# Third query projection with both weight halves in one stationary tile

## The chip, the cores and the metric

One NeuronCore of a Trainium2 chip runs the whole program. The metric is the device time of one execution in microseconds (us), as the median of several runs. A profiled execution of the same program gives the trace that all rows below come from.

## What is computed

The reference is a cross-attention layer over 64 batches of 256 positions of width 320, with 20 heads of width 16, 69 text keys and 8 image keys per batch. Cut to what matters:

```python
q = split_heads(hidden_states @ w_q)             # 256x320 @ 320x320
out = sdpa(q, text @ w_k, text @ w_v)
out += sdpa(q, ip_h @ w_k_ip, ip_h @ w_v_ip, mask=mask_ip)
out = out @ w_out + b_out + hidden_states
```

All of it is float32. The change touches `hidden_states @ w_q` alone.

## The kernel before

After a set-up of about 230 us, in which keys and values of all batches are projected and stored to DRAM, the kernel runs one step per batch. The steps are a software pipeline written out by hand: in step n TensorE (PE) projects the queries of batch n+2 (called e), finds the largest scores of batch n+1 (a), computes the scores of batch n (b), sums the heads of batch n-1 (c), and projects the output of batch n-2 (d). Each engine has its own list of the step's pieces (`step` in each block), and semaphores tie the lists together. The order on PE is: scores 0, heads 0, largest scores 0, **transposes of the attention output of d** (`attn_transpose`, L940 and L941), scores 1, heads 1, largest scores 1, output projection, and so on up to largest scores 4 (L876), the first third of the query projection, scores 6, heads 3, the transposes of the statistics (L883), and then the second and the third part of the query projection.

Float32 products are made from halves. A float32 value is written as hi + lo, both in a format that PE multiplies in one pass, and x·w is taken as hi·hi + hi·lo + lo·hi. For the contraction length 320 = 128 + 128 + 64, `split_product` issues eight products: hi x with hi w, hi x with lo w and lo x with hi w for each of the two full blocks, and two for the last 64 rows, where one tile (`xT2`) holds hi x in its rows 0 to 63 and lo x in its rows 64 to 127, so that one product does hi·hi and lo·hi at once. `project(b, m)` (L854 is the helper's product line) does this for m = 0, 1, 2: 128, 128 and 64 query columns, into the PSUM tiles ps_a, ps_b and ps_a. ScalarE (ACT) then rounds each 64 rows to the hi half (`q_hi`, L1084), and VectorE (DVE) writes the rest, PSUM minus hi, as the lo half into rows 64 to 127 of the same tile (`q_lo`, L1353). The last `q_lo` of a batch raises the semaphore `s_qlo` ("qT_ready") to five for that batch, which says that ps_a is free again.

`attn_transpose` of the next step writes ps_a, so it waits for that fifth count:

```python
if A:
    pe.wait_ge(s_qlo, at(b, QUADS, 4 * QUADS))
```

On DVE a step ends with: the largest scores 4 (L1363 and L1366), L1371, the two `q_lo` of m = 0, the head normalisation `norm(1)` (L1402 and L1406), the two `q_lo` of m = 1, the one `q_lo` of m = 2; the next step begins with the largest scores 0. Steps 2 to 8 also carry leftover set-up work on ACT and DVE (`tail_hi`, and `tail_lo`, L1209) between the two.

Of the kernel before, what the change touches and what calls it, by code (L numbers as in the profile page):

```python
# [5 lines left out]
fp32 = mybir.dt.float32  # L6
f32r = mybir.dt.float32r
fp16 = mybir.dt.float16
ALU = mybir.AluOpType
# [4 lines left out]
P = 128  # L14
B, S, D, C = 64, 256, 320, 512
# [23 lines left out]
QD = 4 * DH  # L39
# [93 lines left out]
def at(i, per, c):  # L133

    reg, off, step = i
    return per * off + c if reg is None else reg * (per * step) + (per * off + c)
# [9 lines left out]
def xattn_kernel(nc, x, ctx, bbox, w_q, w_k, w_v, w_k_ip, w_v_ip, w_out, b_out,  # L146
# [6 lines left out]
    with ctx_stack:  # L153
        def sb(name, shape, dt, stack=ctx_stack):
            return stack.enter_context(nc.sbuf_tensor(name, shape, dt))

        def sem(name):
            return ctx_stack.enter_context(nc.semaphore(name))
# [3 lines left out]
        grid = sb("grid", [P, 4], fp32)  # L162
        own_rows = sb("own_rows", [P, TILES, SLOTS * (SLOT - 2)], fp16)
        wq = [sb(f"wq_{n}", [P, 3, D], f32r) for n in ("hi", "lo")]
        wo = [sb(f"wo_{n}", [P, 3, D], f32r) for n in ("hi", "lo")]
        mask = sb("mask", [P, NT, NB * NIP], fp32)
        values = [sb(f"values{q}", [P, VCOLS], fp16) for q in range(2)]
# [362 lines left out]
        with ExitStack() as st:  # L530
# [5 lines left out]
            xT = [sb(f"xT_{n}", [P, 2, S], f32r, st) for n in ("hi", "lo")]  # L536
            xT2 = sb("xT2", [P, S], f32r, st)
            q_hl = [sb(f"q_hi_lo{q}", [P, QUADS, S], f32r, st) for q in range(2)]
# [11 lines left out]
            ps_a = st.enter_context(nc.psum_tensor("ps_a", [P, 512], fp32))  # L550
            ps_b = st.enter_context(nc.psum_tensor("ps_b", [P, 512], fp32))
# [12 lines left out]
            s_xlo = sem("xT_ready")  # L564
            s_q = sem("q_projected")
            s_qhi = sem("qT_hi_ready")
            s_qlo = sem("qT_ready")
# [19 lines left out]
            s_ye = sem("y_evacuated")  # L587
            s_xk = [sem(f"residual_loaded{q}") for q in range(2)]
            s_z = sem("stats_zeroed")

            def sched(eng, step):
                for b in range(-2, NB + 2):
                    step(eng, (None, b, 1), b)
# [10 lines left out]
            def third(b):  # L604

                return b[1] % 3
# [15 lines left out]
            with nc.Block() as block:  # L622
# [145 lines left out]
                def _(pe):  # L768
# [59 lines left out]
                    mm = nc.tensor.matmul  # L828
# [15 lines left out]
                    def split_product(ps, hi, lo, third_hi, third_lo, w, cols, swap, made, count):  # L844


                        terms = [(a(k), w[n][:, k, cols]) for a, n in ((hi, 0), (hi, 1), (lo, 0)) for k in range(2)]
                        terms += [(third_hi, w[0][:, 2, cols]), (third_lo, w[1][:, 2, cols])]
                        for n, (a, ww) in enumerate(terms):
                            if n == 0:  # L850
                                pe.wait_ge(made, count - 1)
                            if n == 6:
                                pe.wait_ge(made, count)
                            last = mm(ps, ww if swap else a, a if swap else ww, start=n == 0, stop=n == len(terms) - 1)  # L854
                        return last

                    def project(b, m):
                        if m == 2:

                            pe.wait_ge(s_qlo, at(b, QUADS, 2))  # L860
                        if m == 1:
                            pe.wait_ge(s_xlo, at(b, 2, 2))
                        ps = (ps_a, ps_b, ps_a)[m]
                        split_product(ps[0:KW[m], 0:S], lambda k: xT[0][:, k, :], lambda k: xT[1][:, k, :], xT2[:, :], xT2[:, :],
                                      wq, slice(m * P, m * P + KW[m]), True,
                                      s_xlo, at(b, 2, 2)).then_inc(s_q, 1)
# [306 lines left out]
                def _(dve):  # L1173
                    n_setup = [0]

                    def then(ins):

                        n_setup[0] += 1
                        ins.then_inc(s_setup, 1)
                        dve.wait_ge(s_setup, n_setup[0])  # L1180
# [71 lines left out]
                    def split_main(a, raw):  # L1252
                        then(nc.vector.tensor_copy(a[0][:], raw[:]))
                        then(nc.vector.tensor_tensor(a[1][:], raw[:], a[0][:].bitcast(fp32), ALU.subtract))

                    def split_out(raw):

                        then(nc.vector.tensor_copy(wo[0][:, 0:2, :], raw[:, 0:2, :]))
                        nc.vector.tensor_tensor(wo[1][:, 0:2, :], raw[:, 0:2, :], wo[0][:, 0:2, :].bitcast(fp32), ALU.subtract)
                        nc.vector.tensor_copy(wo[0][0:64, 2, :], raw[0:64, 2, :])  # L1260
                        then(nc.vector.tensor_copy(wo[1][64:P, 2, :], raw[64:P, 2, :]))
                        then(nc.vector.tensor_tensor(wo[0][64:P, 2, :], raw[64:P, 2, :], wo[1][64:P, 2, :].bitcast(fp32), ALU.subtract))
                        nc.vector.memset(wo[1][0:64, 2, :].bitcast(fp32), 0.0)
                        then(nc.vector.tensor_copy(bias_hl[0].bitcast(f32r), bias[:]))
                        then(nc.vector.tensor_tensor(bias_hl[1], bias[:], bias_hl[0], ALU.subtract))
                        nc.vector.tensor_copy(wo[1][0:1, 2, :], bias_hl[0][0:1, :])
                        then(nc.vector.tensor_copy(wo[1][32:33, 2, :], bias_hl[1][32:33, :]))
# [14 lines left out]
                    def prepare_main(i):  # L1282
                        n_z = 3 * 2 * QUADS * REG // 4
                        if i < 4:
                            nc.vector.memset(space[QD:P, i * n_z:(i + 1) * n_z].bitcast(fp32), 0.0).then_inc(s_zero, 1)
                        if i == 4:
                            dve.wait_ge(s_w2, 16 * (8 + 3))
                            split_main(wq, raw_q)
                        if i == 5:
                            split_out(raw_o)  # L1290
                        if i in (6, 7):
                            make_mask(i - 6)
                        if i == 6:
                            dve.wait_ge(s_ones, 16)
                            nc.vector.tensor_copy(values[0][:], raw_c[:, 0:VCOLS]).then_inc(s_rawc, 1)
                        if i == 7:
                            nc.vector.tensor_copy(values[1][:], raw_c[:, 0:VCOLS]).then_inc(s_rawc, 1)
                        if i == 8:
                            nc.vector.tensor_copy(
                                own_rows[:].rearrange("p t (n c) -> p (t n) c", n=SLOTS),  # L1300
                                raw_c[:, 0:VCOLS].rearrange("p (n c) -> p n c", c=SLOT)[:, :, 2:SLOT]).then_inc(s_rawc, 1)
                        if i == 11:
                            dve.wait_ge(s_sel, 16)
                            dve.wait_ge(s_zero, 4)
                            for n in range(3):
                                last = nc.vector.tensor_copy(keys[64:P, n, 1, :, :],
                                                             raw_c[64:P, 0:QUADS * REG].rearrange("p (q c) -> p q c", q=QUADS))
                            last.then_inc(s_selu, 1)
                        if i == 12:
                            nc.vector.memset(stats[:], 0.0).then_inc(s_z, 1)  # L1310
                            dve.wait_ge(s_z, 1)
                            nc.vector.memset(stats[:, :, R_ONE:R_ONE + 1], SHIFT).then_inc(s_z, 1)
                            dve.wait_ge(s_z, 2)
# [35 lines left out]
                    def q_lo(e, m):  # L1349
                        ps = (ps_a, ps_b, ps_a)[m]  # L1350
                        for o in range(KW[m] // QD):
                            dve.wait_ge(s_qhi, at(e, QUADS, 2 * m + o + 1))
                            nc.vector.tensor_tensor(q_hl[third(e)][QD:P, 2 * m + o, :], ps[o * QD:(o + 1) * QD, 0:S],  # L1353
                                                    q_hl[third(e)][0:QD, 2 * m + o, :].bitcast(fp32), ALU.subtract).then_inc(s_qlo, 1)

                    def maxima(a, h4):
                        dve.wait_ge(s_mps, at(a, QUADS, h4 + 1))
# [209 lines left out]
```

## Time and profile before

| | us |
|---|---|
| median of 3 runs | 1208.27 (1206.83 to 1210.84) |
| the profiled execution's own time | 1210.46 |
| its span, first to last instruction | 1208.6 |

| engine | busy, us | share of the span |
|---|---|---|
| PE, products | 1141.8 | 94% |
| PE, weight loads | 1109.6 | 92% |
| DVE | 999.3 | 83% |
| ACT | 898.3 | 74% |
| POOL | 855.6 | 71% |

The mean granted TensorE clock is 0.982 of full speed. Busy times are sums over one execution; PE products overlap each other, so their starts, not their durations, tell how long a piece takes. A row of the timeline begins with the start and the duration in us; "x2" means two instructions merged, and a bracket gives the engine's idle time just before and what ended it.

### The profile page before, as it was taken

To read this page: it belongs to the slowest core of one execution; us is meant where nothing else is said; L and a number is where in the kernel's file an instruction comes from. 1 tells how busy PE (TensorE), PEld (TensorE's weight loads), DVE (VectorE), ACT (ScalarE), POOL (GpSimd) and SP (SyncE) were. 2 spreads that over 40 slices of the span, in tenths; PEclk is the share of its full clock that TensorE was granted. 3 is DMA by queue.
4 is the path that set the end of the run, shared out by engine and by line. 5 is a ranking of instruction groups with operands and counts; after the bars stand their busy time and mean duration, and the time that the engine had idled before them with its cause. 6 is when DMAs were issued, how large, how long until landed. Compare 5 with 4: busy or idle time off the path is not lost.

```text
span 1208.6 us, 34030 instructions
## 1 busy us (share of the span) xinstructions
PE 1141.8 (94%) x12734; PEld 1109.6 (92%) x12734; DVE 999.3 (83%) x1937; ACT 898.3 (74%) x1923; POOL 855.6 (71%) x996
## 2 busy tenths in 40 slices
PE   6999899498988999999999999999999999999995
PEld 5899899388988999999999999999999999999994
DVE  5699987488888888888888888888888888888872
ACT  2344344278877888888888888888888888888882
POOL 0143241067766888888888888888888888888895
PEclk9999999799999999999999999999999999999998
DMA  6299797744454555554555555555555555555431
GB/s 181 62 192 211 143 203 146 130 94 110 95 109 105 116 115 117 126 115 115 117 121 119 122 119 120 123 119 117 116 116 116 118 122 116 115 121 120 111 84 45
DMA packets 341747, 146.93 MB, mean 122 GB/s; under 512 B 280784, under 2 KB 332944, under 8 KB 340304
## 3 DMA queue, kind: packets, MB, share of 16 engines
q1 hardware_dynamic: 338896, 137.40, 51.9%
q0 software_dynamic: 2688, 7.34, 1.8%
q8 instruction: 103, 1.69, 0.6%
q14 instruction: 60, 0.49, 0.1%
HBM read 83.79 MB, written 39.90 MB: 102 GB/s over the span
## 4 chain that ended last, share of the span: by engine, by line
PE 81%; DVE 7%; issue 2%; ACT 2%; SPq 2%; POOL 2%; DMA 0%; POOLq 0%; DVEq 0%; ACTq 0%
PE ps_a L854 16%; PE ps_o L925 12%; PE ps_b L854 11%; PE ps_s L895 9%; PE ps_s L901 9%; PE ps_m L876 9%; PE ps_k L209 4%; PE ps_v L209 2%; PE ps_a L840 2%; PE ps_a L940 2%; DVE k_stage L1192 1%; PE ps_m L883 1%; PE ps_b L841 1%; PE ps_b L941 1%; SPq L635 1%
## 5 line engine op out<-in xcount | busy, mean ns | idle before, releaser
L1505 POOL TENSOR_TENSOR prob_lo<-prob,prob_hi 128x512 f16<-128x512 f32 (+1 forms) x448 | 542.6, 1222 | 152.1 <-ACT prob_hi L1135 152.0
L1134 ACT ACTIVATE prob<-ps_s 128x512 f32<-128x512 f32 (+1 forms) x448 | 257.3, 574 | 38.9 <-PE ps_s L901 34.2
L895 PE MATMUL ps_s<-q_hi_lo,keys 128*128 128x256 f32 x960 | 246.9, 296 | 11.2 <-DMA q_hi_extra<-q_hi_lo 10.1
L1135 ACT ACTIVATE prob_hi<-ps_s 128x512 f16<-128x512 f32 (+1 forms) x448 | 257.0, 574 | 0.0
L901 PE MATMUL ps_s<-q_hi_extra,keys 128*128 128x256 f32 x960 | 234.9, 282 | 0.3 <-ACT q_hi_extra L1088 0.3
L1366 DVE TENSOR_REDUCE stats<-ps_m 128x8 f32<-128x552 f32 x320 | 231.0, 722 | 0.0
L925 PE MATMUL ps_o<-values,prob_hi 128*128 128x68 f16 (+7 forms) x3584 | 200.4, 192 | 1.6 <-DVE heads L1406 1.5
L925 PE MATMUL ps_o<-values,prob_lo 128*128 128x68 f16 (+3 forms) x1792 | 190.4, 192 | 0.0
L925 PEld LDWEIGHTS ps_o<-values,prob_hi 128*128 128x128 f16 x3584 | 174.3, 97 | 13.1 <-issue 1.6
L895 PEld LDWEIGHTS ps_s<-q_hi_lo,keys 128*128 128x128 f32 x960 | 173.4, 191 | 11.9 <-DMA q_hi_extra<-q_hi_lo 10.4
L876 PE MATMUL ps_m<-keys,q_hi_lo 128*128 128x308 f32 x640 | 160.6, 333 | 16.6 <-DVE stats L1366 14.6
L901 PEld LDWEIGHTS ps_s<-q_hi_extra,keys 128*128 128x128 f32 x960 | 174.3, 191 | 0.5 <-ACT q_hi_extra L1088 0.5
L925 PEld LDWEIGHTS ps_o<-values,prob_lo 128*128 128x128 f16 x1792 | 166.1, 97 | 0.0
L1513 POOL TENSOR_TENSOR attn<-heads 128x320 f32<-128x320 f32 x128 | 111.5, 871 | 25.3 <-DVE heads L1406 25.3
L196 POOL DMA_DIRECT2D ctx_in<-in_ctx_dram x56 | 31.7, 574 | 128.9 <-DVE context_sums L1243 128.9
L1363 DVE TENSOR_TENSOR ip_masked<-ps_m,stats 128x64 f32<-128x64 f32 x320 | 70.6, 221 | 63.2 <-PE ps_m L876 60.8
L1406 DVE TENSOR_TENSOR heads<-ps_o,inv 128x640 f32<-128x640 f32 x128 | 105.6, 825 | 13.2
L876 PEld LDWEIGHTS ps_m<-keys,q_hi_lo 128*128 128x128 f32 x640 | 97.8, 191 | 19.3 <-issue 17.1
L1499 POOL TENSOR_TENSOR y<-y,x_keep 128x320 f32<-128x320 f32 x128 | 110.4, 884 | 4.4 <-ACT y L1127 4.4
L1432 DVE TENSOR_TENSOR values<-raw_v,own_rows 128x2080 f16<-128x2080 f16 x64 | 99.0, 1547 | 0.0
L1353 DVE TENSOR_TENSOR q_hi_lo<-ps_a,q_hi_lo 64x256 fp32r<-64x256 f32 x192 | 80.9, 421 | 9.2 <-ACT q_hi_lo L1084 0.9
L1084 ACT CAST q_hi_lo<-ps_a 64x256 fp32r<-64x256 f32 x192 | 70.4, 367 | 22.5 <-PE ps_a L854 7.3
(188 smaller groups left out, 2881.9 us busy)
## 6 DMA issues: line engine op xcount, KB each, us to landing
x_in<-in_x_dram SPq DMA_DIRECT2D x64, 320.0 KB, 3.0
q_hi_extra<-q_hi_lo SPq DMA_DIRECT2D x64, 320.0 KB, 3.3
x_keep<-in_x_dram SPq DMA_DIRECT2D x64, 320.0 KB, 3.5
out_dram<-y SPq DMA_DIRECT2D x128, 160.0 KB, 1.8
k_scratch<-k_stage SPq DMA_DIRECT2D x16, 770.0 KB, 6.0
keys<-k_scratch SPq DMA_DIRECT2D x256, 48.1 KB, 2.2
ctx_in<-in_ctx_dram POOLq DMA_DIRECT2D x56, 128.0 KB, 5.8
keys<-k_scratch SPq DMA_DIRECT2D x256, 24.1 KB, 2.2
```

What stands on the lines that cost most here:

```text
L854: last = mm(ps, ww if swap else a, a if swap else ww, start=n == 0, stop=n == len(terms) - 1)
L876: last = mm(ps_m[:, t, 0:QUAD], q_hl[third(b)][:, h4, t * P:(t + 1) * P], keys[:, third(b), 0, h4, KOFF:KOFF + QUAD], start=True, stop=True)
L895: mm(ps, keys[:, n, 0, quad, c:c + P], q_hl[n][:, quad, :], start=i == 0, stop=False)
L901: last = mm(ps, keys[:, n, 1, quad, c:c + P], q_ex[q][:, quad, :], start=False, stop=i == len(QPARTS[t]) - 1)
L925: last = mm(o[:, :, oo:oo + w], stat, v[:, :, a:a + w], start=first, stop=False, skip_group_check=True)
L1134: nc.scalar.activation(prob[:, s, 0:w], ps_s[(b[1] + s) % 2][:, 0:w], ACT.Exp)
L1135: nc.scalar.activation(prob_hi[par(b)][:, s, 0:w], ps_s[(b[1] + s) % 2][:, 0:w], ACT.Exp).then_inc(s_hi, 1)
L1366: nc.vector.tensor_reduce(stats[:, :, R_MT + 4 * h4:R_MT + 4 * h4 + 4], ps[:, :, :, 0:T], AX.X, ALU.max).then_inc(s_mx, 1)
L1406: nc.vector.tensor_tensor(heads[t][:].rearrange("p (h n) c -> p h n c", h=2), o[:, :, :, 1:17], inv[:].rearrange("p (h n o) -> p h n o", h ...
L1499: nc.gpsimd.tensor_tensor(y[par(d)][:, t, :], y[par(d)][:, t, :], x_keep[par(d)][:, t, :], ALU.add).then_inc(s_yr, 1)
L1505: nc.gpsimd.tensor_tensor(prob_lo[par(b)][:, s, 0:w], prob[:, s, 0:w], prob_hi[par(b)][:, s, 0:w], ALU.subtract).then_inc(s_lo, 1)
L1513: nc.gpsimd.tensor_tensor(attn[par(c)][:, t, 0:D].rearrange("p (h c) -> p h c", c=DH), hv[:, :, 0, :], hv[:, :, 1, :], ALU.add)
```

## The change

A new tile `wq_hi_lo` (128 x 3 x 128) holds the last 64 columns of the query weights twice, hi in its columns 0 to 63 and lo in its columns 64 to 127. It is filled once in the set-up by two copies on DVE. The third part of the query projection then takes five products: three with this tile as the stationary operand (hi x of the first two blocks, and `xT2`), which put x·hi into rows 0 to 63 of ps_a and x·lo into its rows 64 to 127, and two of the old kind (lo x with hi w) onto rows 0 to 63. ACT rounds rows 0 to 63 as before. DVE writes rows 0 to 63 minus hi as before, raises a new semaphore `s_qr`, waits for it, and then adds rows 64 to 127 of ps_a to the lo half; this addition raises the fifth count of `s_qlo`.

```diff
@@ -162,6 +162,7 @@
         wq = [sb(f"wq_{n}", [P, 3, D], f32r) for n in ("hi", "lo")]
+        wq_both = sb("wq_hi_lo", [P, 3, P], f32r)
@@ -587,6 +588,7 @@
             s_z = sem("stats_zeroed")
+            s_qr = sem("q_rest_of_last_quad")
@@ -854,13 +856,24 @@
+                    def last_quad(b):
+
+                        mm(ps_a[:, 0:S], wq_both[:, 0, :], xT[0][:, 0, :], start=True, stop=False, skip_group_check=True)
+                        mm(ps_a[:, 0:S], wq_both[:, 1, :], xT[0][:, 1, :], start=False, stop=False, skip_group_check=True)
+                        mm(ps_a[:, 0:S], wq_both[:, 2, :], xT2[:, :], start=False, stop=False, skip_group_check=True)
+                        mm(ps_a[0:64, 0:S], wq[0][:, 0, 2 * P:D], xT[1][:, 0, :], start=False, stop=False, skip_group_check=True)
+                        mm(ps_a[0:64, 0:S], wq[0][:, 1, 2 * P:D], xT[1][:, 1, :], start=False, stop=True, skip_group_check=True
+                           ).then_inc(s_q, 1)
+
                     def project(b, m):
-                        if m == 2:
-
-                            pe.wait_ge(s_qlo, at(b, QUADS, 2))
                         if m == 1:
                             pe.wait_ge(s_xlo, at(b, 2, 2))
-                        ps = (ps_a, ps_b, ps_a)[m]
+                        if m == 2:
+
+                            pe.wait_ge(s_qlo, at(b, QUADS, 2))
+                            last_quad(b)
+                            return
+                        ps = (ps_a, ps_b)[m]
@@ -1286,6 +1299,8 @@
                             split_main(wq, raw_q)
+                            for n in range(2):
+                                nc.vector.tensor_copy(wq_both[:, :, n * 64:(n + 1) * 64], wq[n][:, :, 2 * P:D])
@@ -1351,7 +1366,12 @@
-                                                    q_hl[third(e)][0:QD, 2 * m + o, :].bitcast(fp32), ALU.subtract).then_inc(s_qlo, 1)
+                                                    q_hl[third(e)][0:QD, 2 * m + o, :].bitcast(fp32), ALU.subtract
+                                                    ).then_inc(s_qr if m == 2 else s_qlo, 1)
+                        if m == 2:
+                            dve.wait_ge(s_qr, at(e, 1, 1))
+                            low = q_hl[third(e)][QD:P, 2 * m, :]
+                            nc.vector.tensor_tensor(low, ps[QD:P, 0:S], low.bitcast(fp32), ALU.add).then_inc(s_qlo, 1)
```

The lists of SP, ACT and POOL are the same instructions in the same order. On PE, the end of a step (third part of the query projection) and the transposes of the next step, before:

```order
L854 MATMUL ps_a<-xT_hi,wq_hi 64x256 [waits xT_ready,qT_ready]
L854 MATMUL ps_a<-xT_hi,wq_hi 64x256
L854 MATMUL ps_a<-xT_hi,wq_lo 64x256 x2
L854 MATMUL ps_a<-xT_lo,wq_hi 64x256 x2
L854 MATMUL ps_a<-xT,wq_hi 64x256 [waits xT_ready]
L854 MATMUL ps_a<-xT,wq_lo 64x256
...
L876 MATMUL ps_m<-keys,q_hi_lo 128x308
L940 MATMUL ps_a<-ident,attn 128x128 [waits attn_ready,qT_ready]
```

and with the change:

```order
L861 MATMUL ps_a<-xT_hi,wq_hi_lo 128x256 [waits qT_ready]
L862 MATMUL ps_a<-xT_hi,wq_hi_lo 128x256
L863 MATMUL ps_a<-xT,wq_hi_lo 128x256
L864 MATMUL ps_a<-xT_lo,wq_hi 64x256
L865 MATMUL ps_a<-xT_lo,wq_hi 64x256
...
L889 MATMUL ps_m<-keys,q_hi_lo 128x308
L953 MATMUL ps_a<-ident,attn 128x128 [waits attn_ready,qT_ready]
```

Eight products became five, and the transposes still wait for "qT_ready". On DVE, the end of a step and the start of the next, before:

```order
L1371 TENSOR_REDUCE stats<-ip_masked 128x2x20 [waits masked_ip_ready]
L1353 TENSOR_TENSOR q_hi_lo<-ps_a,q_hi_lo 64x256 [waits qT_hi_ready] x2
L1402 RECIPROCAL inv<-ps_o 128x40 [waits heads_summed]
L1406 TENSOR_TENSOR heads<-ps_o,inv 128x640 [waits inverse_ready,attn_ready]
L1353 TENSOR_TENSOR q_hi_lo<-ps_b,q_hi_lo 64x256 [waits qT_hi_ready] x2
L1353 TENSOR_TENSOR q_hi_lo<-ps_a,q_hi_lo 64x256 [waits qT_hi_ready]
L1363 TENSOR_TENSOR ip_masked<-ps_m,stats 128x2x32 [waits mask_in_stats,max_scores]
```

and with the change:

```order
L1391 TENSOR_REDUCE stats<-ip_masked 128x2x20 [waits masked_ip_ready]
L1368 TENSOR_TENSOR q_hi_lo<-ps_a,q_hi_lo 64x256 [waits qT_hi_ready] x2
L1422 RECIPROCAL inv<-ps_o 128x40 [waits heads_summed]
L1426 TENSOR_TENSOR heads<-ps_o,inv 128x640 [waits inverse_ready,attn_ready]
L1368 TENSOR_TENSOR q_hi_lo<-ps_b,q_hi_lo 64x256 [waits qT_hi_ready] x2
L1368 TENSOR_TENSOR q_hi_lo<-ps_a,q_hi_lo 64x256 [waits qT_hi_ready]
L1374 TENSOR_TENSOR q_hi_lo<-ps_a,q_hi_lo 64x256 [waits q_rest_of_last_quad]
L1383 TENSOR_TENSOR ip_masked<-ps_m,stats 128x2x32 [waits mask_in_stats,max_scores]
```

One instruction stands between the last `q_lo` and the largest scores 0, and it waits for the instruction right ahead of it.

## Rows read from the trace of the kernel before

**Rows 1.** The page, first part: busy time, share and instructions of each engine.

```profile
PE 1141.8 (94%) x12734; PEld 1109.6 (92%) x12734; DVE 999.3 (83%) x1937; ACT 898.3 (74%) x1923; POOL 855.6 (71%) x996
```

**Rows 2.** Stretches: busy PE, weight loads, DVE, ACT, POOL; granted clock; DMA share; GB/s.

```profile
400.00:450.00 50.00, 50.00 (x598) 49.09 (x597) 43.98 (x85) 43.16 (x92) 42.92 (x47) 1.00 0.54 125
```

**Rows 3.** Chain that ended last: first and last regular third query projection.

```profile
396.97 0.91 PE ps_a L854 x8
...
1157.54 0.91 PE ps_a L854 x8
```

**Rows 4.** Timeline of PE, one step from transposes to transposes.

```profile
604.00 0.38 PE L940 MATMUL ps_a<-ident,attn 128*128 128x128 f32 x2
...
604.57 0.48 PE L895 MATMUL ps_s<-q_hi_lo,keys 128*128 128x256 f32 x2
...
613.24 0.40 PE L854 MATMUL ps_a<-xT_hi,wq_hi 128*128 128x256 f32 x2
...
614.15 0.28 PE L895 MATMUL ps_s<-q_hi_lo,keys 128*128 128x256 f32 x1
...
616.20 0.39 PE L854 MATMUL ps_a<-xT_hi,wq_hi 128*64 128x256 f32 x2
...
617.11 0.28 PE L895 MATMUL ps_s<-q_hi_lo,keys 128*128 128x256 f32 x1
...
618.61 0.38 PE L940 MATMUL ps_a<-ident,attn 128*128 128x128 f32 x2
```

**Rows 5.** Timeline of DVE, the end of the same step.

```profile
613.43 0.23 DVE L1363 TENSOR_TENSOR ip_masked<-ps_m,stats 128x64 f32<-128x64 f32 x1 [0.20 <-PE ps_m L876]
...
615.66 0.41 DVE L1402 RECIPROCAL inv<-ps_o 128x40 f32<-128x40 f32 x1
616.17 0.82 DVE L1406 TENSOR_TENSOR heads<-ps_o,inv 128x640 f32<-128x640 f32 x1
617.03 0.88 DVE L1353 TENSOR_TENSOR q_hi_lo<-ps_b,q_hi_lo 64x256 fp32r<-64x256 f32 x2
617.94 0.42 DVE L1353 TENSOR_TENSOR q_hi_lo<-ps_a,q_hi_lo 64x256 fp32r<-64x256 f32 x1
618.81 0.22 DVE L1363 TENSOR_TENSOR ip_masked<-ps_m,stats 128x64 f32<-128x64 f32 x1 [0.45 <-PE ps_m L876]
...
620.97 0.49 DVE L1417 SCALAR_TENSOR_TENSOR aT_lo<-ps_b,value_scale,aT_hi 64x256 fp32r<-64x256 f32 x1
```

**Rows 6.** Timeline of DVE, then of PE, near 214 us: transposes that wait for `q_lo`.

```profile
213.46 0.42 DVE L1353 TENSOR_TENSOR q_hi_lo<-ps_a,q_hi_lo 64x256 fp32r<-64x256 f32 x1 [0.73 <-ACT q_hi_lo L1084]
...
214.02 0.41 PE L840 MATMUL ps_a<-ident,x_in 128*128 128x128 f32 x2 [1.00 <-DVE q_hi_lo L1353]
...
214.63 0.53 PE L876 MATMUL ps_m<-keys,q_hi_lo 128*128 128x308 f32 x2
```

**Rows 7.** Timeline, a step with leftover work: DVE, then PE.

```profile
348.98 1.89 DVE L1209 SCALAR_TENSOR_TENSOR vt_late<-vt_keep,tail_unscale,vt_late 32x320 f16<-32x320 f32 x2 [1.01 <-ACT vt_late L1059]
...
351.04 0.72 DVE L1366 TENSOR_REDUCE stats<-ps_m 128x8 f32<-128x552 f32 x1
...
351.91 0.52 PE L876 MATMUL ps_m<-keys,q_hi_lo 128*128 128x308 f32 x2 [1.51 <-DVE stats L1366]
```

**Rows 8.** Timeline of ACT: third `q_hi`, one step ahead of rows 4.

```profile
602.70 0.36 ACT L1084 CAST q_hi_lo<-ps_a 64x256 fp32r<-64x256 f32 x1 [0.15 <-PE ps_a L854]
```

**Rows 9.** Stretches (columns as rows 2): gaps near 214 us; after two 1.5 us gaps.

```profile
213.00:224.00 11.00, 6.67 (x43) 5.14 (x42) 7.61 (x18) 3.22 (x9) 0.14 (x1) 1.00 0.56 71
...
335.00:338.00 3.00, 3.00 (x15) 3.00 (x14) 2.07 (x4) 0.98 (x3) 0.93 (x1) 0.50 0.64 142
352.00:355.00 3.00, 2.96 (x20) 2.70 (x21) 2.94 (x6) 1.55 (x5) 1.94 (x2) 1.00 0.71 174
```

**Rows 10.** Timeline of DVE, then stretch: the set-up around the weight split.

```profile
98.25 0.65 DVE L1253 CAST wq_hi<-raw_q 128x960 fp32r<-128x960 f32 x1
...
97.00:114.00 17.00, 17.00 (x136) 16.84 (x135) 15.74 (x34) 7.02 (x16) 7.42 (x12) 1.00 1.01 193
```

More of the change, by code:

```diff
@@ L855, in split_product @@
                         return last
+                    def last_quad(b):
[5 more added lines that the diff above has]
+                           ).then_inc(s_q, 1)
                     def project(b, m):
+                        if m == 1:
+                            pe.wait_ge(s_xlo, at(b, 2, 2))
                         if m == 2:
                             pe.wait_ge(s_qlo, at(b, QUADS, 2))
-                        if m == 1:
-                            pe.wait_ge(s_xlo, at(b, 2, 2))
-                        ps = (ps_a, ps_b, ps_a)[m]
+                            last_quad(b)
+                            return
+                        ps = (ps_a, ps_b)[m]
                         split_product(ps[0:KW[m], 0:S], lambda k: xT[0][:, k, :], lambda k: xT[1][:, k, :], xT2[:, :], xT2[:, :],
```

## Prediction
> **What bounds the kernel now.** Start with the page's busy shares [rows 1]: PE is the busiest engine, at 94% with its products and 92% with its weight loads, and DVE follows at 83%. The stretches then show that this is a mean over stages: from about 400 us on, PE works 50.00 us of every 50, DVE 43.98, and the granted clock is 1.00 [rows 2]. That stage holds most of the time. The chain that ended last shows its regular steps: the third query projection starts at 396.97 in the first and at 1157.54 in the last, 52 steps later [rows 3], so a step takes (1157.54 - 396.97) / 52 = 14.63 us. The step I dissect takes 618.61 - 604.00 = 14.61 us between two attention transposes [rows 4].
>
> A PE that never stops does not mean that PE's work is the only thing that sets the step. The timeline of DVE shows a second loop, nearly as long. It runs on PE from the transposes at 604.00 to the largest scores 4, which release DVE at 613.43 [rows 4, 5]: 9.43 us. Then it runs on DVE, without a gap to speak of, through L1402 and the `q_lo` of the second and third part, to 617.94 + 0.42 = 618.36 [rows 5]: 4.93 us. That `q_lo` gives ps_a back, and the transposes of the next step, at 618.61, wait for it. How soon transposes start behind a `q_lo` when it is the last thing they wait for is seen at 214 us: it ends at 213.46 + 0.42 = 213.88 and they start at 214.02, 0.14 later [rows 6]. The second loop therefore takes 9.43 + 4.93 + 0.14 = 14.50 us, only 0.11 short of PE's 14.61.
>
> **What the change takes off PE.** The eight narrow products take 617.11 - 616.20 = 0.91 us, start to start, or 0.114 each; the eight 128-column ones of the first part take 614.15 - 613.24 = 0.91 as well [rows 4], so a wide stationary tile costs no more here. Three products fewer are 0.34 us per step, and PE's own loop falls to 14.27. But all of it is saved between 616.20 and 617.11, beside DVE's part of the second loop. The 9.43 us on PE hold none of it. ACT gets its third part earlier, but the third `q_lo` starts 0.03 after its predecessor ends (617.03 + 0.88 = 617.91) [rows 5], so it waits for DVE's own turn.
>
> **What the change puts on DVE.** Behind the third `q_lo` comes a self-wait and an addition of the same shape, PSUM and SBUF operands of 64x256.
> - The addition: 0.42, the duration of `q_lo`; at most 0.49, that of L1417, which also reads PSUM from row 64 on [rows 5]. I take 0.42, the same operation on the same operands.
> - The self-wait: L1402 ends at 615.66 + 0.41 = 616.07 and L1406, which waits for it, starts at 616.17, so 0.10. Where the semaphore is already up the gap is the 0.03 above [rows 5]. I take 0.10 and keep 0.03 as the lower end. The Trainium skill ("VectorE: DVE Perf Modes", section "The DRAIN you can't avoid") reports that a chain of copies with a semaphore after each took no longer than one with a semaphore only at its end. By that rule the wait is free and the total below is 53 x 0.07 = 3.7 us lower; the 0.10 of L1406 speaks against it.
> - The release of PE: 0.14 [rows 6], against nothing visible today. After a DVE reduction PE restarted 351.91 - (351.04 + 0.72) = 0.15 later [rows 7]; as the lower end, 0.07 less.
> - The transposes, when they really wait, can't load their weights early: they took 214.63 - 214.02 = 0.61 to the next piece there [rows 6], against 604.57 - 604.00 = 0.57 [rows 4]. That is +0.04; at least 0.
>
> Queued behind the wait on DVE are the largest scores 0 and the lo half of the attention output. DVE waits 0.45 us for the first today [rows 5], and PE asks for its result only behind the transposes, scores 1 and heads 1; the second waits for ACT, which waits for the transposes. So neither adds a loss of its own. SP, ACT and POOL issue the same lists as before, DMAs included.
>
> **The sum.** The second loop becomes 9.43 + 0.04 + 4.93 + 0.10 + 0.42 + 0.14 = 15.06 us, longer than PE's 14.27, so it sets the step: +0.45 over 14.61. PE then idles some 0.79 us per step ahead of the transposes. Rows 3 count 52 intervals, hence 53 regular steps: 53 x 0.45 = +23.9.
>
> The seven steps with leftover work differ. There DVE already idles 1.01 us for ACT behind the third `q_lo` [rows 7], so the addition is covered, and ACT's third `q_hi`, which now waits 0.15 for PE [rows 8], comes that much earlier: 7 x 0.15 = -1.0. If that cover were missing they would cost 0.45 each like the others. The first query projections and the first two steps, which no row prices on their own, I bound by 0 and by three times the 0.52 of wait and addition, and take +0.7.
>
> The two set-up copies move 192 columns each. A cast of 960 takes 0.65 [rows 10], so both together cost between 0 and 1.3; I take 0, because PE is busy 17.00 of 17 us around them [rows 10] and has queued work to cover them.
>
> Total: +23.9 - 1.0 + 0.7 = +23.6. The profiled execution took 1210.46 us (span 1208.6), so the changed kernel would take 1234.1 beside it. The median before is 2.2 lower, at 1208.27, which gives **1231.9 us**.
>
> The bounds of the loop: 9.43 + 4.93 + 0.03 + 0.42 + 0.07 = 14.88 (+0.27, 53 times +14.3) and 9.43 + 0.04 + 4.93 + 0.10 + 0.49 + 0.15 = 15.14 (+0.53, +28.1). With the small terms at their ends that is 1221.6 (with -1.0 and 0) to 1239.3 (with 0, +1.6 and +1.3).
>
> **Rivals.**
> 1. *PE alone sets the step, and the addition hides.* For it: PE busy 50.00 of 50 [rows 2]. Then every regular step gives 0.34 back, 53 x 0.34 = 18.0, and with the -1.0 and +0.7 of above the time is about 1190 us. The Trainium skill ("Perfetto Trace Analysis", section "Identifying the Most-Contended Engine") speaks for this case: it says to optimize the engine with the highest occupancy first, which by these rows is PE. The rival decides if the loop through DVE is shorter than 14.27; I find 15.06, and even without wait and addition it is 14.50. By the chain of waits this is nearly excluded, unless the transposes don't hang on that `q_lo`; their place in the code says they do. Chance 0.07.
> 2. *The two loops come out even.* Wait and addition cost next to nothing, and the loop stays near 14.6. Then nothing measurable changes: 1208. It needs wait and addition to cost under about 0.15 together, against 0.42 for a `q_lo` alone [rows 5]. Chance 0.05.
> 3. *The new gap on PE costs clock as well.* After the 1.5 us gap ahead of L876 in the steps with leftover work the granted clock fell to 0.50 (1.2 of 2.4 GHz) over 335 to 338 us and stayed at 1.00 in the next step, behind the gap shown in rows 7 [rows 9]. Three microseconds at half clock do the work of 1.5, so such a step loses 1.5 us. A gap of 0.79 in each step could do that too. Against it: between 213 and 224 us PE was busy only 6.67 of 11 us, with gaps of 1.00 and less, and the clock stayed at 1.00 [rows 9, 6]. If every second step were hit: 26 x 1.5 = 39 us more, about 1271. Chance 0.06.
>
> **How the numbers follow.** The forecast itself gets 0.82: both loops are read from rows, and the term that decides, 0.42 + 0.10, is a repeat of an instruction that stands right ahead. Runs of this kernel can be told apart from about 0.3%, some 4 us. Slower: 0.82 + 0.06 = 0.88; within 0.3%: 0.05; faster: 0.07. The range takes the bounds above, a little lower for the small terms and for a partial overlap and somewhat higher for a few steps hit by the clock: 1220 to 1243.
>
> **What would show it.** Right: in the regular steps PE's rows carry an idle of some 0.8 us ahead of L953, released by DVE L1374, in about 53 steps (40 us in all); the step is about 15.06; L1374 starts 0.10 behind L1368 and lasts 0.42; the steps with leftover work are no longer than before; PE busy in 50 us falls to about 47.4. Wrong: no idle ahead of L953 (rival 1, with steps of 14.27), an L1374 that starts before L1368 ends (rival 2), or a granted clock under 1.00 after 400 us (rival 3). A wait of PE in another place, for ACT or POOL, would mean that my second loop is not the longest one.

## The result and the profile after

The changed kernel takes 1226.34 us (median of 5 runs, 1222.90 to 1226.71), the kernel before 1208.28 (1206.83 to 1210.84): a ratio of 1.0136 [1.0121, 1.0151], or 18 us more. In the profiled executions the span grew from 1208.6 to 1224.8 us, by 16.2.

The page, first part, of the changed kernel answers to [rows 1]:

```profile
PE 1130.2 (92%) x12542; PEld 1082.6 (88%) x12542; DVE 1026.9 (84%) x2003; ACT 898.5 (73%) x1923; POOL 855.0 (70%) x996
```

PE has 192 products fewer and is busy 11.6 us less; DVE has 66 instructions more and is busy 27.6 us more. The engine with the highest share was relieved, and the time rose.

Where the time lies is read from one instruction per step, the first `aT_lo` on DVE (the lo half of the attention output). Its starts in the timeline, at the end of the steps with leftover work and 53 steps later, before:

```profile
386.19 0.74 DVE L1414 SCALAR_TENSOR_TENSOR aT_lo<-ps_a,value_scale,aT_hi 128x512 fp32r<-128x512 f32 x1
...
1161.36 0.75 DVE L1414 SCALAR_TENSOR_TENSOR aT_lo<-ps_a,value_scale,aT_hi 128x512 fp32r<-128x512 f32 x1 [0.51 <-ACT aT_hi L1119]
```

and after:

```profile
386.05 0.74 DVE L1434 SCALAR_TENSOR_TENSOR aT_lo<-ps_a,value_scale,aT_hi 128x512 fp32r<-128x512 f32 x1
...
1177.85 0.75 DVE L1434 SCALAR_TENSOR_TENSOR aT_lo<-ps_a,value_scale,aT_hi 128x512 fp32r<-128x512 f32 x1 [0.79 <-ACT aT_hi L1132]
```

A regular step takes 775.17 / 53 = 14.63 us before and 791.80 / 53 = 14.94 after. The 53 steps account for +16.6, all that lies ahead of them for -0.1 (a later start and shorter steps with leftover work, which cancel, as told below), and the end for -0.3, together 16.2. So the whole loss sits in the regular steps, 0.31 each.

The timeline of PE over one transition from largest scores to transposes answers to [rows 4] and shows the new wait:

```profile
605.82 0.28 PE L861 MATMUL ps_a<-xT_hi,wq_hi_lo 128*128 128x256 f32 x1
...
606.39 0.28 PE L908 MATMUL ps_s<-q_hi_lo,keys 128*128 128x256 f32 x1
...
607.51 0.53 PE L889 MATMUL ps_m<-keys,q_hi_lo 128*128 128x308 f32 x2
608.50 0.44 PE L953 MATMUL ps_a<-ident,attn 128*128 128x128 f32 x2 [0.46 <-DVE q_hi_lo L1374]
...
609.13 0.48 PE L908 MATMUL ps_s<-q_hi_lo,keys 128*128 128x256 f32 x2
```

The five products take 606.39 - 605.82 = 0.57 us, as five of 0.114 should. But the transposes start 0.99 after the largest scores ahead of them and name DVE's addition as what they waited for. The timeline of DVE, the end of that step and then the next one whole, answers to [rows 5]:

```profile
607.56 0.42 DVE L1368 TENSOR_TENSOR q_hi_lo<-ps_a,q_hi_lo 64x256 fp32r<-64x256 f32 x1
608.01 0.43 DVE L1374 TENSOR_TENSOR q_hi_lo<-ps_a,q_hi_lo 64x256 fp32r<-64x256 f32 x1
608.47 0.22 DVE L1383 TENSOR_TENSOR ip_masked<-ps_m,stats 128x64 f32<-128x64 f32 x1
...
617.99 0.23 DVE L1383 TENSOR_TENSOR ip_masked<-ps_m,stats 128x64 f32<-128x64 f32 x1 [0.20 <-PE ps_m L889]
...
622.51 0.42 DVE L1368 TENSOR_TENSOR q_hi_lo<-ps_a,q_hi_lo 64x256 fp32r<-64x256 f32 x1
622.97 0.43 DVE L1374 TENSOR_TENSOR q_hi_lo<-ps_a,q_hi_lo 64x256 fp32r<-64x256 f32 x1
```

The second loop can be read off: transposes to largest scores 4, 617.99 - 608.50 = 9.49; DVE to the end of the third `q_lo`, 622.93 - 617.99 = 4.94; self-wait 608.01 - 607.98 = 0.03; addition 0.43; release of PE 608.50 - 608.44 = 0.06. The sum is 14.95; 14.94 is measured. The waits of the whole execution (us in total, times, longest) agree, for the products and for their weight loads; the list of the kernel before has no wait of these transposes for DVE:

```profile
PE ps_a L953 <- DVE q_hi_lo L1374: 26.9, 61, 0.5
PEld ps_a L953 <- DVE q_hi_lo L1374: 42.1, 61, 0.7
```

Over a stretch of 50 us PE is now busy 48.65, at full clock (columns as in [rows 2]):

```profile
600.00:650.00 50.00, 48.65 (x601) 47.05 (x600) 44.52 (x88) 42.69 (x93) 42.00 (x47) 1.00 0.48 109
```

### The profile page after: what moved, and what is told of

Its sections match the earlier page's. It is cut to its first block, busy times and chain, and to the rows that moved or that the text cites. A ratio compares the mean times of both kernels' runs of the same rounds, so it can differ in the third digit from the quotient of the medians.

```text
span 1224.8 us, 33647 instructions
## 1 busy us (share of the span) xinstructions
PE 1130.2 (92%) x12542; PEld 1082.6 (88%) x12542; DVE 1026.9 (84%) x2003; ACT 898.5 (73%) x1923; POOL 855.0 (70%) x996
## 4 chain that ended last, share of the span: by engine, by line
PE 57%; DVE 25%; issue 4%; ACT 4%; SPq 3%; POOL 2%; DMA 0%; DVEq 0%; POOLq 0%; ACTq 0%
PE ps_a L856 11%; DVE q_hi_lo L1368 9%; PE ps_s L908 7%; PE ps_s L914 7%; PE ps_m L889 7%; PE ps_o L938 6%; PE ps_b L856 6%; DVE heads L1426 4%; PE ps_k L210 3%; PE ps_a L953 3%; ACT q_hi_lo L1097 2%; PE ps_a L842 2%; DVE q_hi_lo L1374 2%; DVE inv L1422 2%; SPq L637 2%
## 5 line engine op out<-in xcount | busy, mean ns | idle before, releaser
L1132 ACT ACTIVATE aT_hi<-ps_a,value_scale 128x512 fp32r<-128x512 f32 x64 | 44.0, 687 | 72.9 <-PE ps_b L954 72.7
L1434 DVE SCALAR_TENSOR_TENSOR aT_lo<-ps_a,value_scale,aT_hi 128x512 fp32r<-128x512 f32 x64 | 48.0, 750 | 51.5 <-ACT aT_hi L1132 51.5
```

## The experiments

Theory A: two loops share the regular step, PE's own (14.61 before, 14.27 with five products) and the one from the transposes through DVE's last work on ps_a back to the transposes; the longer sets the step. The rivals, B and C and later D, stand in the expectations that weigh them. The step in this table is worked out from two starts of the first `aT_lo` in the timeline of DVE, ten steps apart (nine with two additions).

| kernel | median, us | ratio to before | two starts | step |
|---|---|---|---|---|
| five products, no addition | 1200.70 | 0.9929 [0.9904, 0.9954] | 499.42, 644.21 | 14.48 |
| eight products, addition | 1223.84 | 1.0134 [1.0102, 1.0167] | 502.11, 651.48 | 14.94 |
| five products, two additions | 1249.01 | 1.0333 [1.0308, 1.0359] | 508.52, 647.12 | 15.40 |
| after, ps_b transposes first | 1212.32 | 1.0030 [1.0014, 1.0046] | 501.76, 648.98 | 14.72 |
| after, ScalarE copies the low rows | 1204.88 | 0.9971 [0.9957, 0.9985] | 504.67, 649.77 | 14.51 |
| both of these | 1207.64 | 0.9988 [0.9975, 1.0001] | 502.46, 647.57 | 14.51 |
| before, ps_b transposes first | 1208.63 | 1.0007 [0.9992, 1.0021] | 500.95, 647.22 | 14.63 |
| no addition, ps_b first | 1193.05 | 0.9874 [0.9852, 0.9896] | 498.63, 641.50 | 14.29 |
| both, GpSimd adds | 1212.93 | 1.0036 [1.0018, 1.0054] | 503.87, 650.29 | 14.64 |
| both, GpSimd adds later | 1194.73 | 0.9886 [0.9869, 0.9904] | 499.97, 642.78 | 14.28 |

**The change without its addition.**

```
...
-                       ).then_inc(s_qr if m == 2 else s_qlo, 1)
-                       if m == 2:
-                           dve.wait_ge(s_qr, at(e, 1, 1))
-                           low = q_hl[third(e)][QD:P, 2 * m, :]
-                           nc.vector.tensor_tensor(low, ps[QD:P, 0:S], low.bitcast(fp32), ALU.add).then_inc(s_qlo, 1)
+                       ).then_inc(s_qlo, 1)
```

> Five products as changed, without the addition on VectorE (the share of the low weights is left out of the last 64 query columns); the last q_lo itself gives ps_a back. Theory A (the loop transposes, TensorE up to the largest scores 4, VectorE to the last q_lo, transposes sets the step): the step falls from 14.94 by the 0.46 of the addition to 14.48, 53 x 0.46 = 24 us less than the 1226 of the changed kernel, about 1202, with a short wait of TensorE left ahead of the transposes. Rival B (TensorE's own work sets the step once the addition is gone): 14.27 per step, 53 x 0.67 = 35 us less, about 1191, and no wait ahead of the transposes.

It measured 1200.70, near A's 1202 and not B's 1191. A has 9.49 + 4.94 + 0.06 = 14.49 for the second loop without the addition, and the step is 14.48. PE still waits, though the row of busy time doesn't say so; the stretch and the timeline of PE in this kernel:

```profile
600.00:700.00 100.00, 100.00 (x1218) 96.81 (x1217) 88.66 (x174) 87.50 (x189) 86.62 (x96) 1.00 0.52 120
```

```profile
613.09 0.53 PE L889 MATMUL ps_m<-keys,q_hi_lo 128*128 128x308 f32 x2
613.60 0.44 PE L953 MATMUL ps_a<-ident,attn 128*128 128x128 f32 x2
```

PE is 100.00 busy in 100 us, yet the transposes start 0.51 behind the largest scores, where 0.37 is enough (below). The row of the largest scores lasts 0.53, longer than the 0.37 after which the next piece may start, and hides the difference. The waits of the weight loads show it directly, 13.8 / 60 = 0.23 each:

```profile
PEld ps_a L953 <- DVE q_hi_lo L1368: 13.8, 60, 0.3
```

**The addition alone, on eight products:** the kernel after, with the third projection of the kernel before.

```
-                            last_quad(b)
-                            return
-                        ps = (ps_a, ps_b)[m]
+                        ps = (ps_a, ps_b, ps_a)[m]
```

> The addition on VectorE alone: eight products as before, then the addition of rows 64 to 127 of ps_a, which here still hold the first query part (so the lo half of the last 64 query columns is another number). Theory A: the three products lie beside VectorE's part of the loop, so giving them back costs nothing: step 14.94, about 1226, the wait ahead of the transposes shorter by 0.34. Rival B (what TensorE saves and what VectorE adds sum up): 14.94 + 0.34 = 15.28 per step, 53 x 0.34 = 18 us more, about 1244.

1223.84, near A's 1226 and not B's 1244, and a step of 14.94: the same step as with five products. The weight loads of the transposes wait 20.8 / 61 = 0.34 each, against 42.1 / 61 = 0.69 in the changed kernel:

```profile
PEld ps_a L951 <- DVE q_hi_lo L1372: 20.8, 61, 0.4
```

So the 0.34 that PE saves only lengthens its wait: in the changed kernel the saving is worth nothing.

**Two additions in a row.**

```
-                            dve.wait_ge(s_qr, at(e, 1, 1))
                             low = q_hl[third(e)][QD:P, 2 * m, :]
+                            dve.wait_ge(s_qr, at(e, 2, 1))
+                            nc.vector.tensor_tensor(low, ps[QD:P, 0:S], low.bitcast(fp32), ALU.add).then_inc(s_qr, 1)
+                            dve.wait_ge(s_qr, at(e, 2, 2))
                             nc.vector.tensor_tensor(low, ps[QD:P, 0:S], low.bitcast(fp32), ALU.add).then_inc(s_qlo, 1)
```

> The addition issued twice, each behind a wait for the one before (the low rows are counted twice). Theory A: all of it lies on the loop, the step grows by 0.46 to 15.40, 53 x 0.46 = 24 us more, about 1250. Rival C (VectorE has room, and only the first addition met a coincidence of the schedule): clearly less than half of that, under 1238.

1249.01, A's 1250, and 15.40 per step, 0.46 more, which is one addition with its self-wait. The timeline of DVE in this kernel:

```profile
613.32 0.42 DVE L1368 TENSOR_TENSOR q_hi_lo<-ps_a,q_hi_lo 64x256 fp32r<-64x256 f32 x1
613.77 0.43 DVE L1374 TENSOR_TENSOR q_hi_lo<-ps_a,q_hi_lo 64x256 fp32r<-64x256 f32 x1
614.23 0.43 DVE L1376 TENSOR_TENSOR q_hi_lo<-ps_a,q_hi_lo 64x256 fp32r<-64x256 f32 x1
```

The second addition starts 614.23 - 613.77 = 0.46 behind the first: 0.43 for one and 0.03 for the self-wait. It counts in full.

**The ps_b transposes ahead of the ps_a ones.** Only the four into ps_a need the addition to be over.

```
-                            pe.wait_ge(s_qlo, at(b, QUADS, 4 * QUADS))
+                            pe.wait_ge(s_qlo, at(b, QUADS, 4 * QUADS - 1))
...
+                            nc.tensor.transpose(ps_b[:, t * P:(t + 1) * P], attn[par(b)][:, t, 256:DW], ident[:])
+                        if A:
+                            pe.wait_ge(s_qlo, at(b, QUADS, 4 * QUADS))
...
```

> The changed kernel, with the two transposes into ps_b moved ahead of the four into ps_a; only the four wait for the addition. Theory A (it is the wait at this place): the 0.2 us of two transposes go into the gap, the step falls to about 14.74, 53 x 0.2 = 11 us less, about 1216. Rival C (VectorE's amount of work sets the step): no change, 1226.

1212.32: A, with 14.0 us less than the changed kernel where 11 were expected; 53 x 0.22 = 11.7 of them lie in the regular steps. The timeline of PE:

```profile
602.42 0.53 PE L889 MATMUL ps_m<-keys,q_hi_lo 128*128 128x308 f32 x2
602.79 0.38 PE L951 MATMUL ps_b<-ident,attn 128*128 128x128 f32 x2
603.40 0.66 PE L957 MATMUL ps_a<-ident,attn 128*128 128x128 f32 x4 [0.24 <-DVE q_hi_lo L1377]
```

The two transposes now fill part of the wait, and the step falls by 0.22. DVE's work is the same as in the changed kernel, so rival C's "no change, 1226" is out: what counts is what stands in the loop.

**The same order on the kernel before**, as a control (the edit is the one above).

> The kernel before (eight products, no addition) with the two transposes into ps_b ahead of the four into ps_a, and only the four waiting for VectorE's last subtraction. Theory A (TensorE's own loop of 14.61 is already the longer one in the kernel before, the second loop 14.50): no gain, 1208, 1205 to 1211. Rival (in the kernel before the second loop sets the step too, or both do in turn): 0.1 to 0.2 a step less, 1198 to 1203.

No gain: 1208.63, and 14.63 as before. What shortens the step by 0.22 where the second loop is the longer one gives nothing here. The kernel before was bound by PE's own loop, as the prediction had it, by a margin of only 0.11.

**ScalarE frees ps_a.** The low rows are copied to SBUF, and VectorE adds from there; PE's transposes wait for this copy and for the subtraction in place of the addition (their lines are left out here).

```
+                            nc.scalar.copy(prob[QD:P, PAIRS - 1, S:2 * S], ps[QD:P, 0:S]).then_inc(s_ql, 1)
...
-                            nc.vector.tensor_tensor(low, ps[QD:P, 0:S], low.bitcast(fp32), ALU.add).then_inc(s_qlo, 1)
+                            nc.vector.tensor_tensor(low, prob[QD:P, PAIRS - 1, S:2 * S], low.bitcast(fp32), ALU.add).then_inc(s_qlo, 1)
```

> The changed kernel, but ScalarE copies the low rows 64 to 127 of the third projection into unused columns of its buffer prob, so PSUM's ps_a is free as soon as that copy and VectorE's subtraction are done, and TensorE's transposes wait for these two and not for the addition, which VectorE makes from the copy. VectorE has the same addition as before. Theory A (what sets the step is the loop transposes to largest scores 9.49, VectorE to its last subtraction 4.94, release 0.06, which is 14.49 without the addition's 0.46 in it): 14.48 a step, TensorE's own loop of 14.27 close below; about 1202 us, 1198 to 1208. Rival C (VectorE's amount of work sets the step, wherever it stands): no gain, 1226. If ScalarE's copy comes late because of its other work: between the two, with TensorE waiting on ScalarE ahead of the transposes.

1204.88, inside A's range, with 14.51 for 14.48. VectorE's work didn't shrink, so rival C's 1226 is out. The addition itself had become longer, as the row on VectorE shows, but it no longer stood between the subtraction and the transposes:

```profile
604.53 0.89 DVE L1381 TENSOR_TENSOR q_hi_lo<-prob,q_hi_lo 64x256 fp32r<-64x256 f32 x1
```

**Both: the copy, and ps_b first.**

> As the run before, and the two transposes into ps_b stand ahead of the four into ps_a; only the four wait for ScalarE's copy and VectorE's subtraction. Theory A: the second loop falls to about 14.25 (14.48 less the 0.24 that this order gave the changed kernel), so TensorE's own loop of 14.27 sets the step: 18 us under the kernel before, about 1191 us, 1186 to 1197, and TensorE waits for VectorE at almost no step. Rival C (VectorE's amount of work sets the step): 1226.

A miss: 1207.64, not 1191, and the step didn't move from 14.51. The addition had changed its price, as it had in the run before. All 64 of them grouped (ns min/median/max), first in the changed kernel, then in this one:

```profile
L1374 DVE TENSOR_TENSOR q_hi_lo<-ps_a,q_hi_lo x64: 427/427/428, 213.9 to 1175.7; 64x256 fp32r<-64x256 f32 x64
```

```profile
L1383 DVE TENSOR_TENSOR q_hi_lo<-prob,q_hi_lo x64: 422/885/893, 213.3 to 1153.7; 64x256 fp32r<-64x256 f32 x64
```

With both operands in SBUF it lasts 0.89 us in place of 0.43, but 0.42 at its shortest. Beside a long one, at 616.87 us for 0.88, the timeline of POOL has:

```profile
616.79 0.68 POOL L1534 TENSOR_TENSOR prob_lo<-prob,prob_hi 128x256 f16<-128x256 f32 x1
617.42 1.89 POOL L1528 TENSOR_TENSOR y<-y,x_keep 128x320 f32<-128x320 f32 x2
```

and beside the first one, at 213.32 us for 0.42, nothing. So it is with all 64: three are short and have nothing on GpSimd beside them, 61 last 0.88 or 0.89 and begin within a GpSimd instruction. The addition and GpSimd's work get in each other's way. The Trainium skill ("SBUF — State Buffer", section "Who interferes with whom") says that a VectorE instruction with two SBUF inputs contends with a GpSimd instruction that reads SBUF, while one with at most one SBUF input, outside the 2-port perf modes, doesn't; these rows agree. That made DVE late for its next work, the lo half of the attention output. The timeline of DVE, from the largest scores 4 on without a further gap, then that of PE:

```profile
611.89 0.23 DVE L1392 TENSOR_TENSOR ip_masked<-ps_m,stats 128x64 f32<-128x64 f32 x1 [0.20 <-PE ps_m L890]
...
616.87 0.88 DVE L1383 TENSOR_TENSOR q_hi_lo<-prob,q_hi_lo 64x256 fp32r<-64x256 f32 x1
...
618.56 0.74 DVE L1443 SCALAR_TENSOR_TENSOR aT_lo<-ps_a,value_scale,aT_hi 128x512 fp32r<-128x512 f32 x1
```

```profile
604.28 0.52 PE L890 MATMUL ps_m<-keys,q_hi_lo 128*128 128x308 f32 x2
604.85 0.55 PE L857 MATMUL ps_a<-wo_hi,aT_hi 128*128 128x320 f32 x2
```

DVE's way from 611.89 to 619.30 is 7.41, and PE's from the output projection at 604.85 to the next 611.89 is 7.04; with 0.06 between the first `aT_lo`'s end and PE, as above, that is a third loop of 14.51, the step measured. (In the step at 604.85 `aT_lo` ended at 604.79.) So this kernel has the addition in another loop, and at twice its price.

**No addition, ps_b first.** Rival D was open: was 14.48 the floor of PE with five products?

> Five products, no addition (the last 64 query rows lack their small terms), and the two transposes into ps_b ahead of the four into ps_a; only the four wait for VectorE's last subtraction. This takes what was left of the second loop out of TensorE's way. Theory A (the five products save TensorE 0.34 us a step, as the sum of the prediction had it; the run without the addition stopped at 14.48 because the second loop, 9.49 and 4.94 and 0.06, was the longer one there): 14.27 to 14.30 a step and 60 steps of 0.33 less than before, about 1188 us, 1184 to 1193. Rival D (TensorE, shown as busy all the time in the run without the addition, was at its own floor there, and the five products save it 0.14 and not 0.34): 14.48 a step, 1200, as without the reordering.

1193.05, just above A's range of 1184 to 1193 and far from D's 1200, and a step of 14.29, as A had it. D falls. The forecast of 1188 had let 60 steps shrink; the 53 regular ones give 53 x 0.34 = 18.0, which makes 1190. The timeline of PE and the stretch:

```profile
610.96 0.54 PE L889 MATMUL ps_m<-keys,q_hi_lo 128*128 128x308 f32 x2
611.33 0.38 PE L951 MATMUL ps_b<-ident,attn 128*128 128x128 f32 x2
```

```profile
600.00:700.00 100.00, 100.00 (x1227) 98.08 (x1227) 89.91 (x176) 88.20 (x190) 88.02 (x99) 1.00 0.53 121
```

The transposes follow after 0.37. PE's busy time is 100.00 as in the kernel without the addition, whose step is 0.19 longer; the weight loads tell the two apart, 98.08 against 96.81 (and 98.22 in the kernel before, in the same 100 us). The Trainium skill ("Perfetto Trace Analysis", section "Identifying the Most-Contended Engine") calls the busy time of the weight loads the better measure, since products are pipelined; here the rows agree.

**GpSimd adds.** As in the run with both, with the addition on GpSimd at the start of its next step; PE waits for it ahead of the largest scores 4.

```
...
+                            nc.gpsimd.tensor_tensor(low, prob[QD:P, PAIRS - 1, S:2 * S], low.bitcast(fp32), ALU.add).then_inc(s_qa, 1)
...
```

> The whole computation: ScalarE copies the low rows into prob, the two ps_b transposes stand first, as in the run with both, and GpSimd makes the addition at the start of its next step in place of VectorE, whose addition from the copy lasted 0.88 us in place of 0.43. Theory A with TensorE's own loop at 14.28 and GpSimd's step (12.8 us busy of 14.51, some 0.7 more) not the longest: 14.28 to 14.35 a step, 1188 to 1196, faster than the kernel before by over 1%. If the addition delays GpSimd's subtraction for the low probabilities so far that TensorE waits for it: between 1196 and 1208. Rival D (TensorE's floor at 14.48): 1200.

A miss: 1212.93. PE now waits at another place, ahead of the largest scores 3, for DVE, and on DVE the spreading of the values, which reads two SBUF operands too, has become longer. Its 64 instructions grouped, then the timeline of PE:

```profile
L1459 DVE TENSOR_TENSOR values<-raw_v,own_rows x64: 1236/2022/2253, 240.5 to 1177.4; 128x2080 f16<-128x2080 f16 x64
```

```profile
611.35 0.52 PE L893 MATMUL ps_m<-keys,q_hi_lo 128*128 128x308 f32 x2 [0.15 <-DVE stats L1393]
```

Its median was 1564 ns before and in the changed kernel. The addition on GpSimd delays the subtractions for `prob_lo` behind it, so that the spreading now begins early in the first of them, 608.40 - 608.15 = 0.25 us behind its start, with 608.15 + 1.17 - 608.40 = 0.92 still to run. POOL, then DVE:

```profile
608.15 1.17 POOL L1554 TENSOR_TENSOR prob_lo<-prob,prob_hi 128x512 f16<-128x512 f32 x1
```

```profile
608.40 2.03 DVE L1459 TENSOR_TENSOR values<-raw_v,own_rows 128x2080 f16<-128x2080 f16 x1
```

**GpSimd adds later**, behind its third subtraction.

```
                             rest(2)
+                        if A and (n is None or n > 0):
+                            pool.wait_ge(s_lo, at(b, PAIRS, 3))
+                            q_sum(a)
+                            pool.wait_ge(s_qa, at(a, 1, 1))
```

> As the run with GpSimd's addition at the start of its step, but the addition stands behind GpSimd's third subtraction for the low probabilities, so that VectorE's spreading of the values (2.03 us in that run, 1.56 in the changed kernel) no longer meets GpSimd's four subtractions in a row, and the addition's 0.75 us fall ahead of a place where GpSimd waits for ScalarE anyway (0.54 to 0.77). Theory A with the collision as the reason of that run's 14.65 a step: VectorE's spreading at 1.56 again, TensorE's own loop sets the step at 14.28 to 14.4, 1189 to 1199 us, faster than the kernel before by about 1%. If GpSimd's amount of work (13.3 us busy of 14.65) is the reason wherever the addition stands: 14.6 a step, 1208 to 1213 again.

1194.73, faster than the kernel before by 1.1%, with the whole computation done. The values are back at 1562 ns, and the step is PE's own 14.28:

```profile
L1459 DVE TENSOR_TENSOR values<-raw_v,own_rows x64: 1245/1562/2056, 240.3 to 1158.1; 128x2080 f16<-128x2080 f16 x64
```

The amount of work on GpSimd is the same as in the run before, so its place was the reason there. It is not the unbroken row of subtractions that the expectation names: three still stand in a row here, and in the kernels before and after as well. What changed is how much of the first one is left when the spreading begins, 601.28 + 1.17 - 601.99 = 0.46 in place of 0.92:

```profile
601.28 1.17 POOL L1545 TENSOR_TENSOR prob_lo<-prob,prob_hi 128x512 f16<-128x512 f32 x1 [0.57 <-ACT prob_hi L1159]
```

```profile
601.99 1.56 DVE L1459 TENSOR_TENSOR values<-raw_v,own_rows 128x2080 f16<-128x2080 f16 x1
```

The spreading is 0.47 shorter for 0.46 less to wait out, as if it went on only when that subtraction had ended.

## Why the prediction was right, and where its terms were off

- **What binds.** Two loops, 0.11 apart, PE's the longer: confirmed by the control and by the kernel without the addition.
- **PE saves 0.34 a step, and none of it counts in the changed kernel.** Both halves hold. 14.63 - 14.29 = 0.34 comes out where nothing else is in the way, and eight products with the addition have the step of five with it. The kernel without the addition also shows why this couldn't be a gain of 18 us even if the addition were free: the second loop stops the step at 14.48.
- **The second loop sets the step.** Right, but at 14.94, where the sum had 15.06. PE's part took 9.49 against 9.43 + 0.04, DVE's 4.94 against 4.93, the addition 0.43 against 0.42. Two small terms were sized too high: the self-wait, taken at 0.10 and measured at 0.03, and the release, taken at 0.14 and measured at 0.06. The self-wait of L1406, which served as the model, is not that of an addition directly behind a `q_lo`; the lower end, the gap where the semaphore is already up, was the fitting row. Why L1402 and L1406 stand 0.10 apart stays open. By the rule of the Trainium skill quoted there ("VectorE: DVE Perf Modes", section "The DRAIN you can't avoid") the wait is free, the total lower by 3.7; for the addition the rows agree with the rule. The release of 214 us came from a stretch of the start; at full flow it was nearer to the lower end of 0.07. Together these make 791.80 - 775.17 = +16.6 over the 53 steps in place of +23.9.
- **The steps with leftover work and the start.** The estimate was -1.0 and +0.7. Measured up to the start of the first `aT_lo`, the start cost 271.24 - 267.00 = +4.2, and the seven steps after it took 114.81 in place of 119.19, -4.4. That they cancel is luck. Whether they belong to the change isn't shown. For the start, the addition alone doesn't do it: with eight products and the same addition the first `aT_lo` starts at 267.67. But with five products and the addition from ps_a it starts late in all three traces, at 269.29, 270.92 and 271.24, and in the nine others between 266.57 and 268.59. The granted clock was lower there, in the stretch of the kernel before, then after:

```profile
240.00:250.00 10.00, 8.72 (x59) 7.75 (x58) 7.77 (x15) 7.58 (x18) 7.16 (x7) 0.86 0.40 77
```

```profile
240.00:250.00 10.00, 8.31 (x40) 7.76 (x41) 6.42 (x11) 5.04 (x10) 4.31 (x4) 0.67 0.47 82
```

Of the seven steps, three were about 1.5 longer before, with falls of the granted clock which the ones after lacked. The second of the seven, without a fall in either trace, took 16.48 before and 16.49 after, so the 0.15 each that the estimate expected from ACT's earlier `q_hi` didn't come; that the addition is covered there did. Between 280 and 400 us falls are missing in all four traces with an addition from ps_a, and each of the other eight has one to three; why, no run shows. Two of them, in the stretches (columns as in [rows 2]) of the kernel before, then after:

```profile
300.00:310.00 10.00, 9.73 (x76) 9.46 (x77) 7.90 (x16) 6.36 (x14) 5.28 (x5) 0.83 0.53 114
330.00:340.00 10.00, 8.44 (x66) 8.07 (x67) 7.87 (x13) 6.41 (x13) 5.96 (x6) 0.83 0.61 136
```

```profile
300.00:310.00 10.00, 8.32 (x83) 7.69 (x80) 9.28 (x18) 7.70 (x15) 6.52 (x9) 1.00 0.58 135
330.00:340.00 10.00, 8.33 (x94) 7.67 (x93) 9.19 (x18) 8.04 (x18) 7.46 (x10) 1.00 0.49 122
```

- **Rivals.** PE alone (1190) and an even finish (1208) did not come; the addition costs what `q_lo` costs. The clock stayed at 1.00 from 400 us until the last regular step, with a gap in every step, so the third did not come either. (The gaps between 213 and 224 us, which spoke against it, were up to 1.05, not 1.00.)
- **The signs named beforehand.** The idle ahead of L953 is there in 61 places, but its rows give 26.9 us, not 40, PE is busy 48.65 in 50 us, not 47.4, and L1374 starts 0.03 behind L1368, not 0.10. Part of that is the shorter loop. The rest is the way the rows count: start to start the transposes stand 0.99 behind the largest scores where 0.37 is enough, 0.62 lost, of which the row shows 0.46.

The measured median is 1226.34 for the 1231.9 forecast. In the profiled executions +16.2 stand against the forecast +23.6, 7.4 less; the two small terms make 53 x 0.15 = 8.0 of it, and the rest of the sum gave a little back.

## What to carry to other kernels

Before relieving the busiest engine, look for a second loop through it and another engine, and add it up from start to start; here it was 0.11 us shorter than that of a PE busy all the time, and without the addition the step stopped 0.15 below the old one, where PE alone would have given 0.34. Work added to the engine that closes that loop lengthened it by the full 0.46 here, though that engine was idle for 17% of the time before. So take the buffer out of the loop first (a copy by an engine with room, the independent transposes ahead of the wait), then look at what the moved work meets in its new place: with the addition on GpSimd, behind its third subtraction, the saving is there, 1194.73 against 1208.36.

## What the runs showed of the hardware

- The same addition of 64x256 took 427 ns with one operand in PSUM, in all 64 instances. With both operands in SBUF it took 0.42 us where GpSimd had nothing beside it (3 instances) and 0.88 to 0.89 where it had (61).
- The spreading of values on VectorE, both operands in SBUF, lasted 2.03 us where it began with 0.92 of a GpSimd subtraction still to run, 1.56 with 0.46, and 1.24 at its shortest. What counted was how the two engines stood to each other in time; the work was the same.
- VectorE waiting for its own previous instruction cost 0.03 us between a subtraction and an addition, the gap also seen where the semaphore is already up; between L1402 and L1406 it was 0.10 [rows 5].
- Two kernels with PE busy 100.00 us of 100 had steps 0.19 apart. The busy time of the weight loads and the gaps from start to start told them apart.
